# Delta-rule levels of a language-model tower: U taken as the turned T, with gram products and first filter taps moved

### What does this kernel compute?

```python
kb = k * beta[..., None]
M = jnp.where(strict_lower, jnp.einsum('bhncd,bhnmd->bhncm', kbc, kc), 0.0)
T = jax.scipy.linalg.solve_triangular(eye + M, jnp.broadcast_to(eye, M.shape), lower=True, unit_diagonal=True)
u = T @ vc
w = T @ kbc
...
local_short = _fir_conv(v_direct, fir_short_w)
local_long = _fir_conv(v_direct, fir_long_w)
stats = jnp.concatenate([_per_head_stats(local_short), _per_head_stats(local_long),
                         _per_head_stats(delta_out), _per_head_stats(v_direct)], -1)
```

### Which lines change?

In levels 1 to 5 only T is corrected by a product; U is then T turned by TensorE (four transposes a step, two steps after the P of the same tile) and copied out by ScalarE. In level 6 only U is corrected, as before. The four gram products of a round move from its start into the end of the round before it (two ahead of the shared experts' second products, two between them), for the first round to the end of the first head; M gets another place in memory, and the small statistics tiles too. In the first head VectorE does 36 of the 64 taps of the long filter; the other 28 go two by two into 14 pauses of the first round's levels, and the pieces of the statistics behind them.

```diff
+        SHORT_AT = (3, 2)
+        FIRST_TAPS = 36
+        def long_at(b):
+            return (6, 1) if b == 0 else (1, 2)
...
+        def gram_tensor(pe, n):
+            if n == 0:
+                pe.wait_ge(S["unitT_ready"], 6)
+            elif n == 1:
+                pe.wait_ge(S["fir_ready"], 4)
+            else:
+                pe.wait_ge(S["gram_ready"], n - 1)
+            odd = n % 2
+            r = slice(64 * odd, 64 * odd + 64)
+            for t in range(2 * (n // 2), 2 * (n // 2) + 2):
+                tt = slice(t * P, (t + 1) * P)
+                for c in range(KD):
+                    at = (KD * (t % 2) + c) * P
+                    last = nc.tensor.matmul(B[7 - odd][:, at:at + P], unitT[r, 1, c, tt], unitT[r, 2, c, tt],
+                                            start=True, stop=True)
+            last.then_inc(S["gram_ps"], 1)
...
             long_fir(pe, 1)
+            for n in range(4):
+                gram_tensor(pe, n)
...
-            long_taps(dve, v, 0, LONG)
+            long_taps(dve, v, 0, FIRST_TAPS)
             head_done(dve, v)
...
+                    if n >= 1:
+                        delta_product(pe, n - 1)
+                    if n >= 2:
+                        delta_turn(pe, n - 2)
...
+        def delta_product(pe, n):
+            t = n % NT
             pe.wait_ge(S["p_ready"], n + 1)
+            if n >= NT:
+                pe.wait_ge(S["u_ready"], n - NT + 1)
+            if n < TURNS:
+                if n >= 2:
+                    pe.wait_ge(S["t_ready"], n - 1)
                 for h in range(H):
-                    nc.tensor.matmul(B[t % 2][:, h * P:(h + 1) * P], U_m[:, t, h, :], P_m[:, t, h, :],
-                                     start=True, stop=True)
-            for h in range(H):
-                last = nc.tensor.matmul(B[2 + t % 2][:, h * P:(h + 1) * P], P_m[:, t, h, :], U_m[:, t, h, :],
-                                        start=True, stop=True)
+                    last = nc.tensor.matmul(B[t % 2][:, h * P:(h + 1) * P], U_m[:, t, h, :], P_m[:, t, h, :],
+                                            start=True, stop=True)
+            else:
...
+                for h in range(H):
+                    last = nc.tensor.matmul(B[2 + t % 2][:, h * P:(h + 1) * P], P_m[:, t, h, :], U_m[:, t, h, :],
+                                            start=True, stop=True)
             last.then_inc(S["d_ps"], 1)
+        def delta_turn(pe, n):
+            if n < TURNS:
+                t = n % NT
+                pe.wait_ge(S["t_ready"], n + 1)
+                if n >= 2:
+                    pe.wait_ge(S["u_ready"], n - 1)
+                for h in range(H):
+                    last = nc.tensor.transpose(B[2 + t % 2][:, h * P:(h + 1) * P], T_m[:, t, h, :], ident[:, :])
+                last.then_inc(S["ut_ps"], 1)
...
+                    if 2 <= n < TURNS + 2:
+                        act.wait_ge(S["ut_ps"], n - 1)
+                        nc.scalar.copy(U_m[:, (n - 2) % NT], B[2 + t % 2][:, :].rearrange("p (h c) -> p h c", h=H))\
+                            .then_inc(S["u_ready"], 1)
...
+                sum_at = SHORT + (LONG - FIRST_TAPS) // 2 - 1 if b == 0 else SHORT - 1
                 if n < SHORT:
                     short_tap(n)
-                elif n < SHORT + 15:
-                    k, part = (3, 1, 0)[(n - SHORT) // 5], (n - SHORT) % 5
+                elif n <= sum_at:
+                    tap = FIRST_TAPS + 2 * (n - SHORT)
+                    long_taps(dve, v, tap, tap + 2)
+                elif n <= sum_at + 15:
+                    k, part = ((3, 0, 1) if b == 0 else (3, 1, 0))[(n - sum_at - 1) // 5], (n - sum_at - 1) % 5
...
+            if ahead:
+                for n in range(2):
+                    gram_tensor(pe, n)
             pe.wait_ge(S["hid_out"], 2)
             second(0)
+            if ahead:
+                for n in range(2, 4):
+                    gram_tensor(pe, n)
             second(1)
```

More of the change, by code:

```diff
@@ L205, in build @@
             "fir_ps", "fir_ready",
-            "gram_ps", "long_ps", "long_tok", "short_ready", "short_ps", "short_tok", "gram_ready", "lm_ready", "u0_ready", "t0_ps", "t0_ready", "p_ps", "p_ready",
-            "d_ps", "tu_ready", "w_ps", "w_ready", "attn_ps", "attn_ready", "ua_ps", "ua_ready",
+            "gram_ps", "long_ready", "long_ps", "long_tok", "short_ready", "short_ps", "short_tok", "gram_ready", "lm_ready", "u0_ready", "t0_ps", "t0_ready", "p_ps", "p_ready",
+            "d_ps", "t_ready", "ut_ps", "u_ready", "tu_ready", "w_ps", "w_ready", "attn_ps", "attn_ready", "ua_ps", "ua_ready",
             "do_ps", "do_ready", "ds_ps", "ds_ready",
@@ L279, in build @@
         zeros = kb[:, 0:HALF]
-        a = Arena(arena_t, 17408, 19456)
+        M_T = Arena(arena_t, 17408, 19456).take(NT, H, P)
+        a = Arena(arena_t, 14608, 16384)
         u_adj = a.take(D)
@@ L298, in build @@
         neg_wT = a.take(NT, KD, P)
-        M_T = a.take(NT, H, P)
         L_T = a.take(NT, H, P)
-        a.at = 13152
+        a.at = 12400
         rows = a.take(NT, EMB_ALL)
@@ L306, in build @@
         lowT = a.take(T, parts=EMB_LOW)
+        assert a.at <= 14608
         P_m = win[:, :, :].rearrange("p w c -> p (w c)").rearrange("p (t h c) -> p t h c", t=NT, h=H)
@@ L644, in turned @@
             eng.wait_ge(S["turn_sb"], KD * (turn + 1))
-        SHORT_AT, LONG_AT = (3, 2), (1, 2)
+        SHORT_AT = (3, 2)
+        FIRST_TAPS = 36
+        def long_at(b):
+            return (6, 1) if b == 0 else (1, 2)
         TAP_CHUNKS = (22, 42, 46, 64)
@@ L797, in unit_turn_scalar, with gram_scalar @@
             nc.scalar.copy(unitT[:, n // KD, n % KD, :], B[UNIT_BANKS[n]][:, :]).then_inc(S["unitT_ready"], 1)
+        def gram_tensor(pe, n):
[14 more added lines that the diff above has]
+            last.then_inc(S["gram_ps"], 1)
+        def gram_scalar(act, n):
+            act.wait_ge(S["gram_ps"], n + 1)
+            t = 2 * (n // 2)
+            nc.scalar.copy(M_T[:, t:t + 2, n % 2:H:2],
+                           B[7 - n % 2][:, :].rearrange("p (t h c) -> p t h c", t=2, h=KD)).then_inc(S["gram_ready"], 1)
         def squares_vector(dve, v):
@@ L841, in long_taps @@
             if end == LONG:
-                v.step(V.tensor_tensor(long_T[:, 0, :], long_T[:, 0, :], long_T[:, 1, :], ALU.add))
+                V.tensor_tensor(long_T[:, 0, :], long_T[:, 0, :], long_T[:, 1, :], ALU.add)\
+                    .then_inc(S["long_ready"], 1)
         def head_done(dve, v):
@@ L891, in first_head_scalar @@
             fir_windows(act, 1)
+            for n in range(4):
+                gram_scalar(act, n)
         def first_head_vector(dve, v):
@@ L899, in first_head_vector, with attn_tensor @@
             unit_vector(dve, v)
-            long_taps(dve, v, 0, LONG)
+            long_taps(dve, v, 0, FIRST_TAPS)
             head_done(dve, v)
[L904 to L913, removed]
-                                                start=True, stop=True)
-                last.then_inc(S["gram_ps"], 1)
+        def attn_tensor(pe, b):
             for t in range(NT):
@@ L925, in attn_tensor @@
             for lv in range(1, LEVELS):
-                n = (lv - 1) * NT
                 for t in range(NT):
-                    pe.wait_ge(S["lm_ready"], n + t + 1)
+                    n = (lv - 1) * NT + t
+                    pe.wait_ge(S["lm_ready"], n + 1)
                     if lv == 1:
@@ L931, in attn_tensor @@
                     else:
-                        pe.wait_ge(S["tu_ready"], n - NT + t + 1)
-                    if n + t >= 2:
-                        pe.wait_ge(S["p_ready"], n + t - 1)
+                        pe.wait_ge(S["t_ready"], n - NT + 1)
+                    if n >= 2:
+                        pe.wait_ge(S["p_ready"], n - 1)
                     for h in range(H):
@@ L938, in attn_tensor @@
                     last.then_inc(S["p_ps"], 1)
-                    if t >= 1:
-                        delta_products(pe, lv, t - 1)
-                    if (lv, t) == LONG_AT:
+                    if n >= 1:
+                        delta_product(pe, n - 1)
+                    if n >= 2:
+                        delta_turn(pe, n - 2)
+                    if (lv, t) == long_at(b):
+                        if b == 0:
+                            pe.wait_ge(S["long_ready"], 1)
+                            pe.wait_ge(S["short_tok"], 1)
                         for u in range(NT):
@@ L948, in attn_tensor @@
                         pe.wait_ge(S["short_ready"], KD)
-                        pe.wait_ge(S["long_tok"], 1)
+                        if b:
+                            pe.wait_ge(S["long_tok"], 1)
                         for half in range(2):
@@ L956, in attn_tensor @@
                             last.then_inc(S["short_ps"], 1)
-                delta_products(pe, lv, NT - 1)
+            delta_product(pe, (LEVELS - 1) * NT - 1)
             for t in range(NT):
```

(65 more changed lines are left out.)

### What does the profiler show before the change?

One profiled execution on the slowest core, in us unless ns is written; L12 is line 12 of the kernel. 1 busy time (PEld: TensorE's weight loads), 2 busy tenths in 40 slices (PEclk: granted clock), 3 DMA queues, 4 the chain that ended last, 5 costly groups with the idle time before them and its releaser, 6 DMA issues.

```text
span 2533.2 us, 36736 instructions
## 1 busy us (share of the span) xinstructions
PE 1969.8 (78%) x13224; PEld 1479.9 (58%) x13224; DVE 1764.2 (70%) x5806; ACT 526.4 (21%) x943; POOL 407.2 (16%) x336
## 2 busy tenths in 40 slices
PE   5688692899894946998968739998867198779996
PEld 4576241777792415866934328678633185568886
DVE  3885699997565899985947999868469993222221
ACT  2222231022222310132223200322222001112221
POOL 2043000001540000005410000034000000324433
PEclk9688795897896976978978859889878598889998
DMA  8301011022000101130010110220001100068886
GB/s 193 63 1 20 5 55 59 9 67 47 21 13 9 46 13 68 20 82 34 4 18 25 34 67 2 67 59 10 9 13 46 67 2 34 34 181 214 218 211 157
DMA packets 158516, 145.36 MB, mean 57 GB/s; under 512 B 102238, under 2 KB 133698, under 8 KB 156242
## 3 DMA queue, kind: packets, MB, share of 16 engines
q1 hardware_dynamic: 114514, 74.24, 11.3%
q10 hardware_dynamic: 26752, 49.89, 6.3%
q0 software_dynamic: 17088, 19.10, 4.3%
HBM read 120.84 MB, written 24.46 MB: 57 GB/s over the span
## 4 chain that ended last, share of the span: by engine, by line
PE 34%; DVE 15%; issue 1%; POOL 1%; ACT 1%; DMA 1%; ACTq 0%; POOLq 0%; SPq 0%; DVEq 0%
PE bank L1984 5%; PE bank L2005 5%; PE bank L1599 5%; PE bank L1614 2%; PE bank L936 2%; PE bank L1082 2%; PE bank L1079 1%; PE bank L1672 1%; PE bank L1766 1%; DVE arena L1488 1%; PE bank L1050 1%; DVE arena L1428 1%; PE bank L1573 1%; DVE arena L1366 1%; DVE arena L1369 1%
## 5 line engine op out<-in xcount | busy, mean ns | idle before, releaser
L1912 POOL DMA_INDIRECT rows_d<-xn,slot_u x48 | 48.3, 1007 | 1592.5 <-DVE slot_u L1882 1579.0
L1599 PE MATMUL bank<-arena 128*128 128x256 f32 x1024 | 250.0, 394 | 0.0
L1573 PE MATMUL bank<-xT,arena 128*128 128x512 f32 x512 | 226.2, 594 | 3.0 <-ACT arena L641 2.3
L1614 PE MATMUL bank<-arena 128*128 128x32 f16 x4096 | 157.2, 192 | 68.5 <-DVE arena L1491 68.5
L1599 PEld LDWEIGHTS bank<-arena 128*128 128x128 f32 x1024 | 192.3, 195 | 22.9
L1614 PEld LDWEIGHTS bank<-arena 128*128 128x128 f16 x4096 | 152.6, 118 | 87.0 <-DVE arena L1491 62.8
L2063 DVE TENSOR_SCALAR arena<-bank,arena 128x256 f32<-128x256 f32 x76 | 37.8, 539 | 217.4 <-PE bank L2005 217.4
L1315 POOL TENSOR_TENSOR arena<-arena,level_mask 128x512 f32<-128x512 f32 x96 | 132.8, 1395 | 269.4 <-ACT arena L1090 137.2
L1573 PEld LDWEIGHTS bank<-xT,arena 128*128 128x128 f32 x512 | 96.9, 190 | 122.5 <-issue 112.8
L839 DVE SCALAR_TENSOR_TENSOR arena<-arena,long_w 128x512 f32<-128x512 f32 x248 | 165.4, 746 | 0.0
L1488 DVE TENSOR_TENSOR arena<-arena,iota_x 128x2048 f16<-128x2048 f16 x128 | 156.2, 1220 | 0.0
(11 more groups left out here) (358 smaller groups left out, 3858.7 us busy)
## 6 DMA issues: line engine op xcount, KB each, us to landing
arena<-in_W ACTq DMA_DIRECT2D x76, 512.0 KB, 4.2
arena<-in_fir_long SPq DMA_DIRECT2D x8, 2048.0 KB, 11.7
arena<-in_downT SPq DMA_DIRECT2D x64, 256.0 KB, 2.7
arena<-in_up SPq DMA_DIRECT2D x16, 1024.0 KB, 8.5
arena<-rows_d ACTq DMA_DIRECT2D x38, 256.0 KB, 3.8
arena<-in_W SPq DMA_DIRECT2D x8, 1024.0 KB, 8.2
rows_d<-arena SPq DMA_DIRECT2D x15, 256.0 KB, 4.5
arena<-in_wq SPq DMA_DIRECT2D x1, 2048.0 KB, 9.3
```

What stands on the lines that cost most here:

```text
L1573: last = nc.tensor.matmul(B[n % 2][:, :], tab_d[:, (n // 2) % 2, n % 2, k, :], xT[:, k, :], start=(k == 0), stop=(k == KD - 1))
L1599: last = nc.tensor.matmul(B[6 + t % 2][:, 0:D], grid[:, j, t * P:(t + 1) * P], tab_u[:, j, :], start=(j == 0), stop=(j == XC - 1))
L1614: last = nc.tensor.matmul(B[n % 4][:, t * YC:(t + 1) * YC], hx[:, t // SIDE, :, t % SIDE], hw[:, i, t // SIDE, :, t % SIDE], start=(i == 0 ...
```

### What were the times without the change?

| what | value |
|---|---|
| time, median of 3 runs | 2534.69 us |
| the profiled execution's own time | 2535.52 us |
| its span in the trace | 2533.2 us |
| TensorE busy, whole span | 1969.8 us (78%) |
| VectorE busy, whole span | 1764.2 us (70%) |
| second round's levels, 674 to 740 us: TensorE busy | 66.00 us of 66.00, granted clock 0.97 |
| the same stretch: VectorE, ScalarE, GpSimd busy | 57.11, 16.37, 28.55 us |
| second round: first gram product, first mask of U, first P | 660.11, 662.54, 673.91 us |
| first head, 84 to 132 us: TensorE, VectorE busy | 27.83, 47.57 us of 48.00, granted clock 0.56 |

### Did it help?

Faster: a run takes 1.2% less time than it did.

The kernel takes 2504.01 us (median, 2503.16 to 2504.68) against 2535.46 us of the kernel before in the same comparison: a ratio of 0.9876, 95% interval 0.9863 to 0.9888, so 31.4 us faster. The profiled execution's span went from 2533.2 to 2501.9 us, 31.3 less, and the stages can be added up.

The account below looks back on a forecast made before the run. The prediction took TensorE to set the pace of the six levels, with VectorE close behind. Savings of 28 (levels), 6 (first head) and 3 us (grams) made 37 us, for 2498 us, range 2486 to 2513.

Parts of the forecast that it names:

- TensorE sets the levels: Six levels, second round: TensorE busy without a gap, 66.00 of 66.00 us, so its work sets the pace.
- VectorE lies close behind: Six levels, second round: VectorE busy 57.11 us against TensorE's 66.00, staying below TensorE on average after the change.
- the saved subtraction: Levels 1 to 5: VectorE loses one subtraction a step, about 0.6 us, so it stays below TensorE on average.
- the levels' term: Levels 1 to 5: a step falls from 2.67 to 2.25 us, 8.4 us a round, about 7 after stalls, 28 in four.
- turns that wait for VectorE: Levels 1 to 5: turns stall on VectorE's uneven pauses before the corrected T is ready, 1.5 us a round.
- The price of the slower kernel: All 20 steps take 3.35 us instead of about 2.75: 48 us more, less 9, 2574 us; slower at 0.04.
- The first head: First round's start: first mask of U near 126 instead of 136.7 us, 11 us saved, 5 given back, net 6.
- The gram products: Other three rounds: 2.4 us saved ahead of the masks, 1.4 paid between second products, 1 us each, 3 us.
- the sum of 37 us: Whole kernel: levels 28, first head 6 and grams 3 us saved, giving 2498 us.

### Why was the prediction right, and which of its terms were not?

**The main cause.** The kernel became 31.4 us faster (2535.46 to 2504.01 us; 37 us and a range of 2486 to 2513 were predicted) because a step of the delta rule's levels holds less work for TensorE, and VectorE was relieved at the same time. From P to P a step takes 2.23 us with two products and four transposes, against 2.67 with three products, and the levels of rounds 2 and 3 fell from 64.3 to 55.7 us. With U's own product and subtraction put back alone, grams and taps still moved, these levels took 64.2 and 64.0 us again and the kernel 2536.15 us, as much as before the change (2536.28 in that comparison). The total meets it in part by chance, since in that run the first head saved 11.3 us and the first round's levels lost 8.9.

**That TensorE sets the levels: right.** The prediction read this from a TensorE without a gap in the levels. With each turn done twice, so that TensorE had the work of three products again while VectorE kept its lighter step, the levels took 63.65 us. **That VectorE lies close behind: right, and closer than argued.** It was taken to be busy in 57.11 of 66 us, but most of what was missing lay ahead of its first subtraction; behind that it waited only 0.7 us in a round's levels 1 to 5 before the change. With TensorE's shorter step but one more subtraction a step, the levels took 61.3 us. So TensorE's saving alone is worth 3.0 us of a round and VectorE's (with the new order at the levels' ends) 0.65; together they are worth 8.6. The prediction named the saved subtraction only as keeping VectorE below TensorE; in fact most of the gain needs it, for with one more, unused subtraction a step the kernel took 2527.0 us.

**The size of the levels' term: too small.** Predicted were 8.4 us a round less 1.5 for turns that wait for VectorE, 28 us in all. Measured were 4.8, 8.6, 8.6 and 7.8, together 29.8; but the first round's 4.8 is what the taps left, and the prediction counted what they take back with the head. Counted that way the levels gave 33.6 us, four times 8.4: the stalls did not come where VectorE had no taps, and TensorE was busy in 55.49 of the third round's 55.71 us. (The price of the slower kernel, 48 us if every step took 3.35, starts from a step of 2.75 us where the forecast has 2.67; with that it is 54.)

**The first head: right.** Predicted 11 us, with 5 given back; U's first mask came at 125.09 instead of 136.70 us, 11.6 earlier, and the first round's levels took 59.54 us against 55.72 in the second, 3.8 given back, with 0.4 more in its attention loop: 7.4 us net, where 6 were predicted. With all 64 taps in the head again (the first mask at 132.41 us, the first round's levels 56.48) the kernel took 2510.26 us. The taps' move pays only because the turn had freed VectorE: with the own product back, the first round's levels took 73.3 us, 8.9 more than before the change, against the 7.3 that the taps' move saves in the head.

**The gram products: wrong.** The step was that rounds 2 to 4 save 2.4 us at their start and pay 1.4 for two gram groups between the second products, 3 us in three rounds. The saving was right: from the last sum's start to the first mask 1.60 us instead of 4.06, so 2.46. The price was mis-sized: the gap between the sums around the two groups rose from 1.72 to 3.56 us, 1.84 more, and the first sum came 0.78 later, since the two groups ahead of the second products were not free either. The end of the second round before (addition, last sum, first mask):

```profile
1169.25 0.69 DVE L1892 TENSOR_TENSOR hid<-hid,bank 128x512 f32<-128x512 f32 x1 [0.18 <-PE bank L1805]
...
1184.11 0.42 DVE L1901 TENSOR_TENSOR hid<-bank,hid 128x256 f32<-128x256 f32 x1 [1.30 <-PE bank L1776]
...
1188.17 0.69 DVE L1155 TENSOR_TENSOR arena<-arena,level_mask 128x512 f32<-128x512 f32 x1 [3.63 <-ACT arena L1090]
```

And after, with the two gram groups (L820) that stand between:

```profile
1148.31 0.69 DVE L1956 TENSOR_TENSOR hid<-hid,bank 128x512 f32<-128x512 f32 x1 [0.18 <-PE bank L1860]
...
1156.94 1.71 PE L820 MATMUL bank<-arena 64*128 64x128 f32 x16
1157.05 0.42 DVE L1965 TENSOR_TENSOR hid<-bank,hid 128x256 f32<-128x256 f32 x1 [1.30 <-PE bank L1831]
...
1160.61 0.42 DVE L1965 TENSOR_TENSOR hid<-bank,hid 128x256 f32<-128x256 f32 x1 [3.14 <-PE bank L1831]
...
1165.79 0.42 DVE L1965 TENSOR_TENSOR hid<-bank,hid 128x256 f32<-128x256 f32 x1 [1.30 <-PE bank L1831]
...
1167.39 0.69 DVE L1204 TENSOR_TENSOR arena<-arena,level_mask 128x512 f32<-128x512 f32 x1 [1.18 <-SPq L2201]
```

From the addition to the mask 18.92 us became 19.08: nothing gained. At the end of the third round the first two groups met a granted clock of 0.67 (from 1666.03 to 1671.28 us, against 1.00 in the same stretch of the second round), and 19.38 us became 20.71. So the three rounds lost 1.7 us where 3 were to be gained. In the first round's start, where no product stood in the way, the same move brought 4.3 us.

**What the sum of 37 us left out.** It took every stage behind the levels as unchanged. From the levels' end to the next mask (in round 4 to the end) rounds 1 to 4 took 2.5, 1.8, 1.8 and 4.0 us longer, 10.0 in all. The grams (1.7) and the attention loop of the first round (0.4) are a fifth of it. The largest pieces found are in code that the change doesn't touch and run at another granted clock: the gate's logits 0.9, 0.8, 0.8 and 0.4 us longer (in the first three rounds at 0.76 before and 0.73 after), and the last round's state-space stage with the router behind it about 3.4. In that stage the same eight records of the products with the matrix C, behind the same 2.02 us of idle time, took 3.88 us before:

```profile
2145.08 3.88 PE L1685 MATMUL bank<-arena,w_C 16*128 16x512 f32 x8 [2.02 <-DVE arena L1736]
```

```profile
2144.00:2148.00 4.00, 2.92 (x7) 1.41 (x8) 2.67 (x4) 0.00 (x0) 0.00 (x0) 1.00 0.00 0
```

and 7.19 us after, where TensorE's clock fell while they ran:

```profile
2110.47 7.19 PE L1740 MATMUL bank<-arena,w_C 16*128 16x512 f32 x8 [2.02 <-DVE arena L1791]
```

```profile
2109.30:2113.30 4.00, 2.83 (x4) 1.27 (x5) 1.76 (x2) 0.00 (x0) 0.00 (x0) 0.65 0.00 0
2113.30:2117.30 4.00, 4.00 (x6) 1.22 (x4) 3.51 (x6) 0.00 (x0) 0.00 (x0) 0.50 0.01 2
```

A granted clock of 1.00 is 2.4 GHz and 0.50 is 1.2. Neither grams nor taps as such do this: with both moved and the own product back, the products with C took 3.98 us in the last round, and this round behind its levels 742.73 us, against 743.48 before the change and 747.48 after. In all four kernels with the turn these products took 7.1 to 7.2 us in the last round. Shorter levels alone are not the reason either: with each turn done twice the last round's levels took 64.99 us, no less than the 64.08 before, and the rest of that round was still 748.64 us.

```profile
2138.98 7.12 PE L1740 MATMUL bank<-arena,w_C 16*128 16x512 f32 x8 [2.02 <-DVE arena L1791]
```

So in these six kernels the longer last round goes with the turn; why the clock falls there was not tested and stays open. About 1.7 us of the 10, in small pieces of either sign, were not assigned.

**The balance, and the luck in it.** On the prediction's own terms the levels gave 33.6 us instead of 28 and the head 7.4 instead of 6; the grams lost 1.7 instead of gaining 3, and the other stages lost 8.0 instead of nothing: 31.3 instead of 37. Two terms were 7.0 us too low and two were 12.7 too high, so that the total came this near is partly luck, though the mechanism of its largest term held.

### What carries over to other kernels?

Where two engines both run nearly without a gap, price a change on both: here relieving TensorE alone was worth 3.0 us of a round and relieving VectorE alone at most 0.65, relieving both 8.6. Work moved into another engine's pauses is free only while that engine stays under the pace of the stage, and a small product slipped between others on a busy TensorE cost all of its time here (1.84 us for two groups of grams). Keep a few microseconds of a forecast for stretches that don't change but run at another clock.

### What did the runs show of the hardware?

- The same code at different moments: from VectorE's first sum in them to the addition of their bias, the gate's logits took from 18.2 to 23.0 us in the six kernels of this study. Both ends are in the kernel with one more subtraction: 23.04 us in its last round, at a granted clock of 0.63, and 18.20 in its third, at 0.81. So runs that differ only elsewhere can differ by 5 us in one such stretch.
- Four transposes of 128x128 float32 take 0.44 us of a step, 0.11 us each, half of a float32 product's 0.22. One transpose's record lasts 273 ns (median of 80 in the third round's levels), so they overlap when they follow each other. The Trainium skill, "TensorE: Matmul & The Clock Gate", section "Part 4: PE-mode transpose", gives about 275 ns for one of bf16 in a kernel's context. The length of a record here agrees with it, but what a transpose costs a busy TensorE is less than half of that.
- VectorE and GpSimd slow each other on two operands in memory. The same 128x1024 square of VectorE (L1236, third round after) took 2.17 us when it began behind GpSimd's mask, and 1.21 when it began ahead of it; then GpSimd's two masks took 3.50 us, against 1.28 for one that began first:

```profile
1203.30 1.28 POOL L1370 TENSOR_TENSOR arena<-arena,level_mask 128x512 f32<-128x512 f32 x1 [0.37 <-PE bank L960]
1203.48 2.17 DVE L1236 TENSOR_TENSOR arena<-arena 128x1024 f32<-128x1024 f32 x1
...
1215.13 1.21 DVE L1236 TENSOR_TENSOR arena<-arena 128x1024 f32<-128x1024 f32 x1
...
1215.29 3.50 POOL L1370 TENSOR_TENSOR arena<-arena,level_mask 128x512 f32<-128x512 f32 x2 [0.70 <-PE bank L960]
```

  The Trainium skill, "SBUF — State Buffer", section "🔬 SBUF: two separate sides", says that a VectorE operation with both inputs in SBUF and a GpSimd operation that reads SBUF hold a shared port in turn, each for its whole instruction, whichever starts first. These rows agree.
